# A graph attention kernel: the last batch's denominators, residual, statistics and store rearranged

### What is the reference?

```python
# B, N, D = 16, 512, 256; 8 heads of DK = 32
q, k, v = heads(x @ Wq), heads(x @ Wk), heads(x @ Wv)
scores = jnp.einsum('bhnd,bhmd->bhnm', q, k) / sqrt_dk
scores = jnp.where(adj.astype(bool)[:, None], scores, -jnp.inf)
attn = jax.nn.softmax(scores, axis=-1)
out = jnp.einsum('bhnm,bhmd->bhnd', attn, v)
out = out.transpose(0, 2, 1, 3).reshape(b, n, d)
x = _layernorm(x + jax.nn.relu(out) @ Wo, axis=-1)
```

### Which lines change?

It concerns the last batch. GpSimd sums the probabilities of group 0 as in the other batches; group 1 is still summed by TensorE, ahead of PV instead of behind it. The residual x is not loaded again: TensorE adds it into the projection's PSUM bank, by multiplying the high and low parts of the transposed x with an identity (add_x). Statistics and normalisation read PSUM. The last multiplication with the inverse denominators, the waits of the projection for it, and the store go in halves. VectorE instead of GpSimd also does the multiplication of group 1 of the batch before. The tables place the jobs anew.

```diff
-SYNC_JOBS_LAST = []
-
-SYNC_JOBS_END = [("max", 1, -1), ("residual", 0, -1), ("store", 0, -2), ("store", 0, -1)]
+SYNC_JOBS_LAST = [("max", 1, 0)]
+
+SYNC_JOBS_END = [("residual", 0, -1), ("store", 0, -2), ("store", 0, -1)]
...
-EXTRA_LAST = [(-1, "den", 1, 0, -1), (-1, "max_t", 1, 0, 0), (1, "pv", 0, 0, 0), (2, "pv", 0, 1, 0),
-              (4, "out", 0, 0, -1), (7, "out", 0, 1, -1), (8, "out", 1, 0, -1), (9, "pv", 0, 2, 0),
-              (10, "out", 1, 1, -1), (11, "pv", 0, 3, 0), (15, "pv", 1, 0, 0), (17, "den", 0, 0, 0),
-              (18, "pv", 1, 1, 0), (23, "pv", 1, 2, 0), (23, "pv", 1, 3, 0), (24, "out_first", 0, 0, 0),
-              (24, "out_first", 1, 0, 0), (30, "den", 1, 0, 0)]
-
-EXTRA_END = [(2, "out", 0, 0, -1), (12, "out", 0, 1, -1), (19, "out", 1, 0, -1), (26, "out", 1, 1, -1)]
+EXTRA_LAST = [(-1, "den", 1, 0, -1), (1, "max_t", 1, 0, 0), (1, "pv", 0, 0, 0), (1, "pv", 0, 1, 0),
+              (4, "out", 0, 0, -1), (6, "out", 0, 1, -1), (8, "out", 1, 0, -1), (8, "pv", 0, 2, 0),
+              (11, "pv", 0, 3, 0), (12, "out", 1, 1, -1), (15, "pv", 1, 0, 0), (17, "den", 0, 0, 0),
+              (18, "pv", 1, 1, 0), (19, "add_x", 0, 0, 0), (22, "add_x", 1, 0, 0), (23, "pv", 1, 2, 0),
+              (23, "pv", 1, 3, 0), (24, "out_first", 0, 0, 0), (25, "out_first", 1, 0, 0), (28, "out", 0, 0, 0)]
+
+EXTRA_END = [(5, "den", 1, 0, -1), (11, "out", 0, 1, -1), (12, "out", 1, 0, -1), (31, "out", 1, 1, -1)]
...
-SCALAR_EXTRA_LAST = [(-1, "evac", 1, -1), (1, "max_t", 1, 0), (12, "evac", 0, 0), (21, "rows", 0, -1),
-                     (25, "rows", 1, -1), (28, "rows", 2, -1), (29, "rows", 3, -1)]
-
-SCALAR_EXTRA_END = [(0, "evac", 1, -1), (9, "rows", 0, -1)]
+SCALAR_EXTRA_LAST = [(-1, "evac", 1, -1), (0, "max_t", 1, 0), (12, "evac", 0, 0), (20, "rows", 0, -1),
+                     (23, "evac", 1, 0), (28, "rows", 1, -1), (28, "rows", 2, -1), (29, "rows", 3, -1)]
+
+SCALAR_EXTRA_END = [(2, "rows", 0, -1)]
...
-GPSIMD_EXTRA_LAST = [(9, "attn", 1, -1), (12, "rstd", 0, -1)]
-
-GPSIMD_EXTRA_END = [(19, "rstd", 0, -1)]
+GPSIMD_EXTRA_LAST = [(7, "rstd", 0, -1)]
+
+GPSIMD_EXTRA_END = [(-1, "rstd", 0, -1)]
...
-VECTOR_EXTRA_LAST = [(-1, "turn", 1, -1), (1, "invert", 1, -1), (1, "spread", 1, -1), (8, "out", 0, -1),
-                     (8, "stats", 0, -1), (9, "out", 1, -1), (11, "stats", 1, -1), (16, "turn", 0, 0),
-                     (16, "mean", 0, -1), (18, "shift", 0, -1), (20, "invert", 0, 0), (26, "spread", 0, 0),
-                     (26, "attn", 0, 0)]
-
-VECTOR_EXTRA_END = [(-1, "turn", 1, -1), (2, "invert", 1, -1), (7, "spread", 1, -1), (7, "attn", 1, -1),
-                    (9, "out", 0, -1), (10, "out", 1, -1), (11, "stats", 0, -1), (12, "stats", 1, -1),
-                    (17, "mean", 0, -1), (26, "shift", 0, -1), (31, "rows", 1, -1), (31, "rows", 2, -1),
-                    (31, "rows", 3, -1)]
+VECTOR_EXTRA_LAST = [(-1, "turn", 1, -1), (-1, "invert", 1, -1), (1, "spread", 1, -1), (2, "attn", 1, -1),
+                     (7, "out", 0, -1), (9, "stats", 0, -1), (13, "out", 1, -1), (13, "stats", 1, -1),
+                     (15, "mean", 0, -1), (16, "turn", 0, 0), (17, "invert", 0, 0), (23, "shift", 0, -1),
+                     (23, "spread", 0, 0), (24, "attn", 0, 0), (28, "turn", 1, 0), (29, "invert", 1, 0),
+                     (30, "out", 0, 0)]
+
+VECTOR_EXTRA_END = [(8, "spread", 1, -1), (9, "attn", 1, -1), (11, "stats", 0, -1), (17, "stats", 1, -1),
+                    (20, "mean", 0, -1), (21, "out", 1, -1), (22, "shift", 0, -1), (28, "rows", 1, -1),
+                    (31, "rows", 2, -1), (31, "rows", 3, -1)]
...
+        def by_vector(b, g):
+
+            return b.off == B - 1 or b.off == B - 2 and g == G - 1
...
+        def sums_of(b, t):
+
+            if in_parts(b):
+                return bank_of("out", t // 2, b)[:, t % 2 * D:(t % 2 + 1) * D]
+            return y[:, t, :]
...
-        def sums_alone(b):
-
-            return b.off == B - 1
+        def sums_alone(b, g):
+
+            return b.off == B - 1 and g == G - 1
...
             def load_residual(b, _):
-                if b.off < B - 1:
-                    wait_apart(sp, out_stored, b.count(16, 0), sp_passed)
-                else:
-                    wait_apart(sp, mask_made, b.count(NT, NT), sp_passed)
-                sp.dma_start(y_of(b), x_v[b.index]).then_inc(
-                    residual_loaded if b.off < B - 1 else last_residual_loaded, 16)
+                if in_parts(b):
+                    return
+                wait_apart(sp, out_stored, b.count(16, 0), sp_passed)
+                sp.dma_start(y[:, :, :], x_v[b.index]).then_inc(residual_loaded, 16)
 
             def store(b, _):
+                if in_parts(b):
+                    for u in (1, 0):
+                        wait_apart(sp, last_normed[u], 2, sp_passed)
+                        sp.dma_start(out_v[b.index, :, 2 * u:2 * u + 2, :], y_of(b)[:, 2 * u:2 * u + 2, :]
+                                     ).then_inc(out_stored, 16)
+                    return
                 wait_apart(sp, normed, b.count(NT, NT), sp_passed)
                 sp.dma_start(out_v[b.index], y_of(b)).then_inc(out_stored, 16)
...
+                if sums_alone(b, g):
+                    if t == 0:
+                        pe.wait_ge(max_done, b.count(TILES, TILES))
+                    for i in range(HG):
+                        mm = pe.matmul(bank_of("den", g, b)[i * DK:(i + 1) * DK, :], ones[:, :],
+                                       probs_t[:, slot_of(g, t), i, :], start=(t == 0), stop=(t == NT - 1))
+                    if t == NT - 1:
+                        mm.then_inc(den_ready, 1)
                 for i in range(HG):
                     h = g * HG + i
                     mm = pe.matmul(ps_pv[i * DK:(i + 1) * DK, :], v_sb[b.parity][:, t, h * DK:(h + 1) * DK],
                                    probs_t[:, slot_of(g, t), i, :], start=(t == 0), stop=(t == NT - 1))
-                if not sums_alone(b):
-                    mm.then_inc(pv_ready, 1)
-                    return
-                if t == 0:
-                    pe.wait_ge(max_done, b.count(TILES, TILES))
-                if t == NT - 1:
-                    mm.then_inc(last_pv_ready, 1)
-                for i in range(HG):
-                    mm = pe.matmul(bank_of("den", g, b)[i * DK:(i + 1) * DK, :], ones[:, :],
-                                   probs_t[:, slot_of(g, t), i, :], start=(t == 0), stop=(t == NT - 1))
                 mm.then_inc(pv_ready, 1)
...
             def project_out_first(b, u, _, bank):
 
                 wait(pe, attn_ready, b.count(2, 1))
-                wait(pe, residual_added, b.count(2, 0))
-                wait(pe, den_turned, b.count(2, 0))
-                wait(pe, max_copied, b.count(2, 2))
+                wait_last_bank(b)
                 for i in range(2):
                     t = 2 * u + i
                     pe.matmul(bank[:, i * D:(i + 1) * D], attn_t[0][:, t * P:(t + 1) * P], w_o[:, 0, :],
-                              start=(i == 0), stop=False, skip_group_check=True)
+                              start=(i == 0 and begins("out_first", u)), stop=False, skip_group_check=True)
+
+            def begins(job, u):
+
+                return [j for _, j, part, _, _ in EXTRA_LAST if j in ("out_first", "add_x") and part == u][0] == job
+
+            def wait_last_bank(b):
+
+                wait(pe, residual_added, b.count(2, 0))
+                wait(pe, den_turned, b.count(2, 1))
+                wait(pe, v_copied, b.count(2, 2))
+                wait(pe, max_copied, b.count(2, 2))
+
+            def add_x(b, u, _, bank):
+
+                wait_last_bank(b)
+                if u == 0:
+                    pe.wait_ge(ident_r_made, 1)
+                for i in range(2):
+                    t = 2 * u + i
+                    for k in range(KT):
+                        for part in (x_hi, x_lo):
+                            pe.matmul(bank[:, i * D + k * P:i * D + (k + 1) * P],
+                                      part[b.parity][:, k, t * P:(t + 1) * P], ident_r[:, :],
+                                      start=(i == 0 and k == 0 and part is x_hi and begins("add_x", u)), stop=False,
+                                      skip_group_check=True)
 
             def project_out(b, u, i, bank):
 
-                wait(pe, attn_ready, b.count(2, 2))
+                wait(pe, attn_ready, b.count(2, 2 + (u if in_parts(b) else 0)))
...
-                    if not (sums_alone(b) and g == G - 1):
-                        wait(act, probs_summed, b.count(2 * (NT - 1), (NT - 1) * (g - 1) + max(1, t)))
+                    wait(act, probs_summed, b.count(2 * (NT - 1), (NT - 1) * (g - 1) + max(1, t)))
...
+                    act.wait_ge(idents_made, 1)
+                    act.copy(ident_r[:, :], ident[:, :]).then_inc(ident_r_made, 1)
...
             def turn(b, g):
 
-                if sums_alone(b):
```

(93 more changed lines are left out.)

### Where does the old version spend its time?

One profiled execution on the slowest core, in us unless ns is written; L12 is line 12 of the kernel. 1 busy time (PEld: TensorE's weight loads), 2 busy tenths in 40 slices (PEclk: granted clock), 3 DMA queues, 4 the chain that ended last, 5 costly groups with the idle time before them and its releaser, 6 DMA issues.

```text
span 722.0 us, 12642 instructions
## 1 busy us (share of the span) xinstructions
PE 694.8 (96%) x3736; PEld 411.0 (57%) x3736; DVE 575.9 (80%) x1498; ACT 581.6 (81%) x1137; POOL 517.4 (72%) x416
## 2 busy tenths in 40 slices
PE   7899999999999999999999999999999999999994
PEld 6655656556655655665565566556556655645442
DVE  4687788888888888888888888888887887878764
ACT  4059888989798888989888898988979798888852
POOL 4007986868798687879868787886878788687600
PEclk9999999999999999999999999999999999999998
DMA  8777565566748555674855768475566757445201
GB/s 237 157 175 176 140 118 143 155 121 170 173 97 212 124 151 130 163 170 107 198 133 152 133 158 168 115 197 128 152 140 148 175 118 193 112 119 90 73 16 59
DMA packets 98947, 102.80 MB, mean 142 GB/s; under 512 B 40000, under 2 KB 66112, under 8 KB 98880
## 3 DMA queue, kind: packets, MB, share of 16 engines
q1 hardware_dynamic: 97792, 100.95, 58.8%
q10 hardware_dynamic: 1088, 1.05, 0.4%
HBM read 34.60 MB, written 8.39 MB: 60 GB/s over the span
## 4 chain that ended last, share of the span: by engine, by line
PE 82%; DVE 8%; issue 4%; ACT 3%; DMA 2%; SPq 0%; POOLq 0%; POOL 0%; DVEq 0%; ACTq 0%
PE ps_st L509 18%; PE ps_pv L525 16%; PE ps_s L490 15%; PE ps_short L565 10%; PE ps_short L606 8%; PE ps_short L578 6%; DVE ps_s L760 5%; PE ps_short L544 4%; PE ps_st L513 3%; PE ps_short L554 2%; ACT probs_t L664 1%; DVE lo_q L774 1%; ACT ps_st L676 1%; DMA k_pack<-lo_k 1%; DMA probs_t<-in_wk 1%
## 5 line engine op out<-in xcount | busy, mean ns | idle before, releaser
L760 DVE CUSTOM_DVE_ANT_0 ps_s<-ps_s,mask 128x512 f32<-128x512 f32 x512 | 351.6, 698 | 96.2 <-PE ps_s L490 94.2
L664 ACT ACTIVATE probs_t<-ps_st 128x512 f32<-128x512 f32 x512 | 301.9, 597 | 92.6 <-PE ps_st L509 74.3
L897 POOL TENSOR_TENSOR probs_sum<-probs_sum,probs_t 128x512 f32<-128x512 f32 x240 | 305.5, 1303 | 17.8 <-ACT probs_t L664 13.4
L490 PE MATMUL ps_s<-k_pack,q_pack 96*128 96x512 f32 x512 | 226.5, 442 | 4.4 <-DMA k_pack<-lo_k 2.3
L509 PE MATMUL ps_st<-q_pack,k_pack 97*128 97x512 f32 x512 | 225.5, 444 | 2.2 <-ACT ps_st L676 1.8
L676 ACT CAST ps_st<-mask_t 128x512 f32<-128x512 bf16 x368 | 219.1, 596 | 3.3 <-DMA mask_t<-mask 0.9
L897 POOL TENSOR_TENSOR probs_sum<-probs_t 128x512 f32<-128x512 f32 x120 | 150.1, 1280 | 84.9 <-ACT probs_t L664 84.9
L509 PEld LDWEIGHTS ps_st<-q_pack,k_pack 97*128 97x128 f32 x512 | 96.4, 189 | 116.2 <-ACT ps_st L676 85.4
L525 PE MATMUL ps_pv<-probs_t,v_sb 128*32 128x512 f32 x1024 | 132.9, 602 | 0.0
L490 PEld LDWEIGHTS ps_s<-k_pack,q_pack 96*128 96x128 f32 x512 | 99.0, 193 | 20.5 <-DVE row_max L760 6.0
L903 POOL TENSOR_TENSOR rstd<-var_eps,minus_half 128x4 f32<-128x4 f32 x16 | 16.3, 1017 | 85.4 <-DVE var_eps L839 85.4
(11 more groups left out here) (108 smaller groups left out, 758.1 us busy)
## 6 DMA issues: line engine op xcount, KB each, us to landing
adj_in<-in_adj SPq DMA_DIRECT2D x32, 512.0 KB, 3.7
q_pack<-hi_q SPq DMA_DIRECT2D x64, 256.0 KB, 4.2
k_pack<-hi_k SPq DMA_DIRECT2D x64, 256.0 KB, 5.4
q_pack<-lo_q SPq DMA_DIRECT2D x32, 256.0 KB, 4.0
k_pack<-lo_k SPq DMA_DIRECT2D x32, 256.0 KB, 5.9
x_in<-in_x SPq DMA_DIRECT2D x30, 256.0 KB, 3.0
y<-in_x SPq DMA_DIRECT2D x15, 512.0 KB, 4.0
out<-y SPq DMA_DIRECT2D x15, 512.0 KB, 3.2
```

Source lines behind the costliest of these rows:

```text
L490: pe.matmul(ps_s[n % 2][:, :], q_pack[b.parity][0:ROWS, g * HG + i, t * P:(t + 1) * P], k_pack[b.parity][0:ROWS, g * HG + i, :], start=Tru ...
L664: act.activation(probs_t[:, slot_of(g, t), i, :], ps_st[n % ST_BANKS][:, :], ACT.Exp, scale=SCALE).then_inc(probs_ready, 1)
L760: dve.tensor_tensor_reduce(ps_s[n % 2][:, :], ps_s[n % 2][:, :], mask[b.parity][:, t, :], 1.0, -3.0e38, ALU.add, ALU.max, row_max[b.parity ...
L897: ins = pool.tensor_tensor(probs_sum[g][:, i, :], so_far[:, i, :], probs_t[:, slot_of(g, t), i, :], ALU.add)
```

### How fast was the old version?

| | |
|---|---|
| median of 3 runs | 723.82 us (722.69 to 724.67) |
| the profiled execution | 723.77 us, its span 722.0 us |
| busy over the span: PE, DVE, ACT, POOL | 96%, 80%, 81%, 72% |
| granted TensorE clock, mean | 0.992 |
| PE busy in 686 to 698 us, and in 698 to 710 us | 11.95 of 12 us, 11.92 of 12 us |
| PE busy in 710 to 722 us, granted clock | 2.46 of 12 us, 0.82 |
| store of the last batch (512 KB) | issued at 718.61 us |

### What happened to the run time?

The edit saved 0.69% of the run time.

| | before | after |
|---|---|---|
| median | 723.8 us (6 runs, 722.69 to 724.67) | 718.53 us (6 runs, 717.71 to 720.59) |
| ratio of the runs | | 0.9931, 95% interval 0.9913 to 0.9949 |
| the profiled execution, its span | 723.77 us, 722.0 us | 717.71 us, 715.9 us |
| granted TensorE clock, mean | 0.992 | 0.998 |

The kernel is 5.3 us faster between the medians; the prediction was 720.3 us, 3.5 us faster, with a range of 718.5 to 722.2 us.

A forecast was written before the change was run, and what follows sets the result against it. TensorE was taken to bound the last batch, with a 13 us chain on nearly idle engines behind it. Gains of 0.5 + 2.6 + 0.4 = 3.5 us gave 720.3 us, with 8 chances in 10 for 718.5 to 722.2 us.

The forecast's parts named there:

- The forecast sum of 3.5 us: Whole kernel: 0.5 us on TensorE, 2.6 us in the chain behind it and 0.4 us in the store, giving 720.3 us.
- TensorE's part of the last batch: Last batch up to the last PV and sum matmuls: net gain about 0.5 us, perhaps more where new matmuls fill waits.
- The ones-matmuls of group 0 less the sum over GpSimd's result: TensorE, last batch: four quads of 0.86 us go, 3.4 us, and one sum of 1.0 us comes.
- the bound of 1.9 us: TensorE, last batch: adding x brings 16 matmuls of 128 columns at 0.12 us each, at most 1.9 us.
- The chain from the last PV or sum matmuls to the last statistics: Behind TensorE's last PV or sum matmuls: about 7.0 us before, 4.4 us after, a gain of 2.6 us.
- the reason given first: Chain: the last quad's denominators are ready 0.86 us before PV ends, so transposition and reciprocal are hidden.
- The store in halves: End of the kernel: storing in halves should bring some 0.4 us of the store's 3.4 us.
- The way to slower: Last batch: GpSimd ends some 5 us late, VectorE holds back seeds, kernel takes 726 us; chance of slower 0.06.
- twelve additions: GpSimd, group 0 of the last batch: 1.3 us each, 15.6 us in a row, from about 680 to near 696 us.

### Why was the prediction right?

The direction, the range and the mechanism were right; that the sum came so near is in part luck, as errors in its terms cancel. Point by point:

**The main cause.** Of the 5.3 us between the medians (723.8 to 718.53 us) some 3.2 us are the change's, and the largest part of these comes from GpSimd taking over the denominators of group 0 in the last batch. With these sums put back on TensorE and all else left, the kernel took 721.86 us, ratio 0.9985 to the kernel before; TensorE's last PV matmul came 2.5 us later, counted from the start of the last period, and so did the end (41.4 us instead of 38.9 us). TensorE bounds the last batch: nothing hid the 3.4 us of ones-matmuls that it was spared, for one sum of 1.0 us. All else in the change is together worth 0.7 us (42.1 to 41.4 us): it takes 2.4 us out of the chain behind TensorE's work and lays 1.8 us on TensorE ahead of it.

**Where the other 2 us come from.** The forecast sum of 3.5 us is 0.3 us above what the last period gave (42.1 to 38.9 us, 3.2 us) and 1.8 us short of the medians. Against the last period its terms were 0.2 us too low on TensorE, 0.2 us too high in the chain and 0.3 us too high in the store. What it did not foresee lies in the first 50 us, where the change does nothing. There the granted TensorE clock drops in some runs of either kernel and not in others: the profiled run of before had two drops and began its last period at 679.86 us, that of after had none and began it at 676.97 us, and with the changed kernel run again, two drops put the start at 679.09 us. Run against itself, the kernel before gave medians of 723.74 and 722.5 us. Over 54 further runs of it the median was 722.68 us, against 719.30 us over 12 of the changed kernel: 3.4 us. The eight shortest of the 54 are those at a mean granted clock of 0.996, the eight longest those at 0.990. The first six runs of before had no run on its lowest step (721.0 to 721.4 us), while three of the first six of after were on theirs; the 5.3 us contain that luck, and it brought the median of 718.53 us to within 0.03 us of falling out of the range. Whether the change also makes drops rarer is open.

**TensorE's part of the last batch: forecast 0.5 us, measured 0.7 us.** The terms are other ones. The ones-matmuls of group 0 less the sum over GpSimd's result came to 2.5 us, as forecast (2.4 us). The 16 matmuls that add x cost 1.3 us, not the bound of 1.9 us: with them left out TensorE ended 1.3 us sooner. They follow each other by 0.11 us, and part of that time filled waits. But 0.5 us of new waits stand at the beginning of the last period, where TensorE had none before: for ScalarE's copy of the PV bank and for VectorE's multiplication for batch 14, which GpSimd did before. In the timeline after:

```profile
678.10 0.35 ACT L758 CAST ident_r<-ident 128x128 fp32r<-128x128 f32 x1
678.30 0.66 ACT L740 ACTIVATE attn_t<-ps_pv 128x512 f32<-128x512 f32 x1
...
679.10 1.92 PE L548 MATMUL ps_pv<-probs_t,v_sb 128*32 128x512 f32 x16 [0.20 <-ACT attn_t L740]
...
682.34 1.10 PE L642 MATMUL ps_short<-w_o,attn_t 128*128 128x256 f32 x4 [0.29 <-DVE attn_t L857]
```

2.5 - 1.3 - 0.5 is 0.7 us. Just ahead of ScalarE's copy stands a new instruction of 0.35 us, the cast of the identity that x is multiplied by. The copy begins 1.33 us behind the start of the last period, in the kernel before 1.12 us; whether the cast makes the wait of 0.20 us, and what the multiplication by GpSimd would have cost here, no run shows.

**The chain from the last PV or sum matmuls to the last statistics: forecast 4.4 us, measured 4.46 us.** It is 2.4 us shorter where 2.6 us were forecast: the old length, read as about 7.0 us, was 6.85 us. What was off is the reason given first, that the denominators come 0.86 us sooner. With them behind PV again the chain took 5.03 us, so the order brings 0.6 us; a part was hidden behind the projection of group 0, which keeps TensorE busy for 1.8 us behind the last PV matmul. The last multiplication in one piece made the chain 0.2 us longer. The additions of the residual are the largest term: with VectorE adding x again the chain took 5.75 us, 1.3 us more. The three make 2.1 of the 2.4 us; each was measured with the others in place, so they need not add up.

**The residual as a whole gained nothing.** The prediction counted TensorE's cost in one sum and the two additions saved in another, and did not set them against each other. TensorE pays 1.3 us for x on the path, the chain saves 1.3 us, and normalising becomes 0.3 us longer. With the residual left to VectorE the last period took 38.6 us instead of 38.9 us. Measured over whole runs the two can't be told apart (719.05 us in 6 runs against 719.33 us in 6).

**The store in halves: forecast 0.4 us, measured 0.1 us.** The mis-sized term is what stands in front of it. VectorE's three rows of the normalisation took 1.45 us from PSUM, against 1.06 us from SBUF before:

```profile
717.46 1.06 DVE L850 TENSOR_SCALAR adj_in<-adj_in,rstd,shift 128x256 f32<-128x256 f32 x3
```

From the end of these rows to the end of the span it took 3.5 us before (718.52 to 722.0) and 3.0 us after (712.91 to 715.9). With the rows read from SBUF and the store in halves, the part behind the statistics took 6.20 us instead of 6.61 us: the 0.4 us are there, and reading PSUM takes 0.3 us of them. The Trainium skill, "VectorE: DVE Perf Modes", section "Mode 2×_2P — use both read ports for one tensor", says that this mode, in which one source is read through two ports, needs SBUF, since PSUM has only one read port. The two lengths, 1.45 us from PSUM and 1.06 us from SBUF, agree with that in direction.

**The way to slower did not happen.** GpSimd was to end its twelve additions near 696 us and might have been late. It ended at 693.57 us, 16.6 us behind the start of the last period (the forecast was 16: 696 us less 679.86 us), and TensorE asked for the result 0.8 us later. GpSimd had begun 0.9 us behind that start and needed 15.7 us, forecast 15.6.

### What carries over to other kernels?

Before an engine that bounds a stage is given work to shorten a chain behind it, set both sides against each other in one sum: here 16 matmuls cost what two additions had cost, while handing sums to an engine with idle time was worth their full length (3.4 us) less the 1.0 us that taking the result back costs. Compare two traces from an instruction that both share just ahead of the change: the difference of medians contained 2 us from a stretch that the change does not touch. When a kernel's runs fall into steps, compare it with itself once before a difference of the size of a step is believed.

### What did the runs show of the hardware?

The granted clock can fall, or not, behind the same wait. In both first profiles TensorE idles 2.31 us around 20 us, until a DMA has laid out k. Before, with the clock at 0.50 in the window of 22 to 24 us (1.2 of 2.4 GHz), start, length, operation:

```profile
21.28 0.69 PE L490 MATMUL ps_s<-k_pack,q_pack 96*128 96x512 f32 x1 [2.31 <-DMA k_pack<-lo_k]
...
22.41 0.63 PE L490 MATMUL ps_s<-k_pack,q_pack 96*128 96x512 f32 x1
```

After, at 1.00:

```profile
21.17 0.50 PE L505 MATMUL ps_s<-k_pack,q_pack 96*128 96x512 f32 x1 [2.31 <-DMA k_pack<-lo_k]
...
21.86 0.40 PE L505 MATMUL ps_s<-k_pack,q_pack 96*128 96x512 f32 x1
```

Nor does the length of the wait decide it alone. In the run with the last multiplication in one piece TensorE waited 1.66 us there and the clock fell (0.71 in the window of 22 to 24 us); in the repeated run of the changed kernel it waited 1.61 us and the clock stayed at 1.00 from 20 to 24 us.

The start of the last period shows the cost of such drops: 678.5 to 678.7 us with the drop in the window of 40 to 50 us alone, 679.0 to 680.0 us with a second one, 676.97 us with none. The Trainium skill, "TensorE: Matmul & The Clock Gate", section "What's actually happening", says that at its start one kernel counts different numbers of slow matmuls from run to run. The traces agree, and show the same later: drops at 20 and at 40 us come in some runs and not in others. The 54 runs of before lie between 721.03 and 724.80 us.

Statistics from PSUM cost VectorE hardly more than from SBUF (423 ns against 414 ns for a row of 256), while the normalisation's rows went from 411 to 537 ns. These are means of the profile's groups, in which the instructions overlap.
